# A second block of x loaded and measured ahead of the first projection, in a graph layer kernel on one core

## What was changed

SyncE issues the load of x's second block directly behind the first, ahead of W_down, Wl, Wr and att. VectorE takes the second block's statistics behind the first block's, ahead of the compares of the search, and its factors behind these compares, ahead of the scaling of W_down. The first index steps move ahead of the work on att and on the columns of Wl and Wr. The first block's down projection is issued in two halves on TensorE, with the first small index product between them. No computation is added or left out.

```diff
--- before.py
+++ after.py
@@ -328,11 +328,11 @@
                 sp.dma_start(W_BUFS[i], W[r * 128:r * 128 + 128, :]).then_inc(w_ld[i % 4], 16)
 
             load_rows_of_x(0)
+            load_rows_of_x(1)
             sp.dma_start(wd, W_down.rearrange("(k p) h -> p k h", p=128)).then_inc(ld_wd, 16)
             sp.dma_start(wl, Wl.rearrange("(k p) h -> p k h", p=128)).then_inc(ld_wd, 16)
             sp.dma_start(wr, Wr.rearrange("(k p) h -> p k h", p=128)).then_inc(ld_wd, 16)
             sp.dma_start(att8[:, :], att.rearrange("h d -> (h d)").partition_broadcast(128)).then_inc(ld_wd, 16)
-            load_rows_of_x(1)
             load_rows_of_x(2)
             sp.wait_ge(tab_ready, 1)
             sp.dma_start(edge_tab.rearrange("(p b) w -> p b w", p=PR), tab_sb).then_inc(tab_stored, 16)
@@ -897,16 +897,36 @@
             at.add(v.tensor_copy(rmsw[:, :], ps[3][:, 0:KD]))
             row_stats(0)
             row_factors(0)
+            row_stats(1)
             dve.wait_ge(search_pe, 2)
             for i in range(RK):
                 c = slice(512 * i, min(512 * i + 512, N))
                 last = TT(less[:, c], ps[5 + i][0:PR, 0:c.stop - c.start], nrow[0:PR, c], ALU.is_lt)
             last.then_inc(search_dve, 1)
             at.wait()
+            row_factors(1)
             dve.wait_ge(ld_wd, 64)
             for k in range(KD):
                 last = TS(wd[:, k, :], wd[:, k, :], rmsw[:, k:k + 1], None, ALU.mult)
             last.then_inc(wd_ready, 1)
+
+
+            dve.wait_ge(search_pe, 3)
+            v.memset(ix[:, 2, T:], float(E))
+            v.tensor_copy(ix[:, 2, 0:T], ps[3][0:PR, 0:T]).then_inc(search_dve, 1)
+            dve.wait_ge(search_dve, 2)
+            first = ix[:, 2, 0:T]
+
+            def floor_div(to, a, d, margin, w):
+                at.link(TS(ix[:, w, 0:T], a, 1.0 / d, -margin, ALU.mult, ALU.add))
+                at.link(TS(to, ix[:, w, 0:T], RNE, -RNE, ALU.add, ALU.add))
+
+            floor_div(ix[:, 4, 0:T], first, G, 0.45, 3)
+            at.link(STT(ix[:, 5, 0:T], ix[:, 4, 0:T], -float(G), first, ALU.mult, ALU.add))
+            at.link(TS(ix[:, 5, 0:T], ix[:, 5, 0:T], 0.5, None, ALU.is_gt))
+            dve.wait_ge(search_pe, 4)
+            at.link(TT(ix[:, 6, 0:T], ps[3][0:PR, 16:16 + T], first, ALU.is_gt))
+            TT(ix[:, 7, 0:T], ix[:, 5, 0:T], ix[:, 6, 0:T], ALU.mult).then_inc(search_dve, 1)
             TS(att2[:, :], att8[:, :], NEG_SLOPE, None, ALU.mult)
             at.link(TS(att8[:, :], att8[:, :], 1.0 - NEG_SLOPE, None, ALU.mult))
             for i, w in enumerate((wl, wr)):
@@ -914,26 +934,6 @@
                 last = RED(wlin[:, :, H * i:H * i + H], heads_view(tmpX), AXX, ALU.add)
                 at.link(last)
             dve.sem_inc(wlin_ready)
-
-
-            dve.wait_ge(search_pe, 3)
-            v.memset(ix[:, 2, T:], float(E))
-            v.tensor_copy(ix[:, 2, 0:T], ps[3][0:PR, 0:T]).then_inc(search_dve, 1)
-            dve.wait_ge(search_dve, 2)
-            first = ix[:, 2, 0:T]
-
-            def floor_div(to, a, d, margin, w):
-                at.link(TS(ix[:, w, 0:T], a, 1.0 / d, -margin, ALU.mult, ALU.add))
-                at.link(TS(to, ix[:, w, 0:T], RNE, -RNE, ALU.add, ALU.add))
-
-            floor_div(ix[:, 4, 0:T], first, G, 0.45, 3)
-            at.link(STT(ix[:, 5, 0:T], ix[:, 4, 0:T], -float(G), first, ALU.mult, ALU.add))
-            at.link(TS(ix[:, 5, 0:T], ix[:, 5, 0:T], 0.5, None, ALU.is_gt))
-            dve.wait_ge(search_pe, 4)
-            at.link(TT(ix[:, 6, 0:T], ps[3][0:PR, 16:16 + T], first, ALU.is_gt))
-            TT(ix[:, 7, 0:T], ix[:, 5, 0:T], ix[:, 6, 0:T], ALU.mult).then_inc(search_dve, 1)
-            row_stats(1)
-            row_factors(1)
             at.link(TT(ix[:, 8, 0:T], ix[:, 4, 0:T], ix[:, 5, 0:T], ALU.add))
             dve.wait_ge(search_pe, 5)
             at.add(v.memset(ix[:, 9, 0:T], 0.0))
@@ -1356,13 +1356,15 @@
                         last = nc.tensor.transpose(ps[(4 * b + j) % 3][:, c * PR:c * PR + PR], wraw[0:PR, j // 2, at_c:at_c + 128], ident[0:PR, 0:PR])
                     last.then_inc(xT_pe, 1)
 
-            def hidden(b):
-                pe.wait_ge(xT_act, 4 * b + 4)
-                pe.wait_ge(hT_act, b)
-                for h in range(2):
+            def hidden(b, halves=range(2)):
+                if halves[0] == 0:
+                    pe.wait_ge(xT_act, 4 * b + 4)
+                    pe.wait_ge(hT_act, b)
+                for h in halves:
                     last = chain(ps[4][:, h * BR:h * BR + BR].rearrange("p (t r) -> p t r", t=2),
                                  [(wd[:, k, h * 128:h * 128 + 128], xnT[b][:, :, k, :]) for k in range(KD)])
-                last.then_inc(hT_pe, 1)
+                if halves[-1] == 1:
+                    last.then_inc(hT_pe, 1)
 
             def left_right(b):
                 pe.wait_ge(hT_act, b + 1)
@@ -1390,9 +1392,10 @@
                 last = chain(ps[3][0:PR, t:t + 1], [(less[:, nodes], onesb[:, 0:1])] + [(passed_row[:, k, nodes], row_len[:, 0:1]) for k in range(RK)])
             last.then_inc(search_pe, 1)
             pe.wait_ge(wd_ready, 1)
-            hidden(0)
+            hidden(0, (0,))
             pe.wait_ge(search_dve, 2)
             chain(ps[3][0:PR, 16:16 + T], [(shiftA, ix[:, 2, 0:T]), (shiftB, ix[:, 2, 1:T + 1])]).then_inc(search_pe, 1)
+            hidden(0, (1,))
             pe.wait_ge(search_dve, 3)
             mm(ps[3][0:PR, 32:32 + T], before, ix[:, 7, 0:T], start=True, stop=True)
             mm(ps[3][0:PR, 48:48 + T], ones[0:PR, 0:PR], ix[:, 7, 0:T], start=True, stop=True).then_inc(search_pe, 1)
```

More of the change, by code:

```diff
@@ L909, in _ @@
             last.then_inc(wd_ready, 1)
[L910 to L916, removed]
             dve.wait_ge(search_pe, 3)
@@ L934, in _ @@
             TT(ix[:, 7, 0:T], ix[:, 5, 0:T], ix[:, 6, 0:T], ALU.mult).then_inc(search_dve, 1)
-            row_stats(1)
-            row_factors(1)
+            TS(att2[:, :], att8[:, :], NEG_SLOPE, None, ALU.mult)
+            at.link(TS(att8[:, :], att8[:, :], 1.0 - NEG_SLOPE, None, ALU.mult))
+            for i, w in enumerate((wl, wr)):
+                at.link(TT(tmpX, w, att2[:, None, :].to_broadcast([128, 2, HID]), ALU.mult))
+                last = RED(wlin[:, :, H * i:H * i + H], heads_view(tmpX), AXX, ALU.add)
+                at.link(last)
+            dve.sem_inc(wlin_ready)
             at.link(TT(ix[:, 8, 0:T], ix[:, 4, 0:T], ix[:, 5, 0:T], ALU.add))
```

## What the kernel has to compute

```python
xn = _layernorm(x, axis=-1)
# graph branch
ms = jnp.mean(jnp.square(xn), axis=-1, keepdims=True)
h = (xn * jax.lax.rsqrt(ms + EPS) * rms_w) @ W_down        # 1024 -> 256
xl = (h @ Wl).reshape(n, H, D)                             # 256 -> 4 heads of 64
xr = (h @ Wr).reshape(n, H, D)
msg = xl[src] + xr[dst]
act = jnp.where(msg > 0, msg, NEG_SLOPE * msg)
e = jnp.einsum('ehd,hd->eh', act, att)
# softmax of e over the edges with the same dst, then the weighted sum of xl[src], @ W_up
```

## The kernel as it stood

| | before |
|---|---|
| median of 3 runs | 1219.62 us (1218.81 to 1220.53) |
| the profiled execution's own time | 1220.42 us |
| its span in the profile | 1218.6 us |
| PE (TensorE) busy | 1071.5 us (88%) |
| DVE (VectorE) busy | 755.1 us (62%) |
| ACT (ScalarE) busy | 617.8 us (51%) |
| POOL (GpSimd) busy | 592.5 us (49%) |
| chain that ended last | PE 46%, POOL 25%, issue 12%, DVE 10%, DMA 4% |

### One profiled run, no edit

One profiled execution on the slowest core, in us unless ns is written; L12 is line 12 of the kernel. 1 busy time (PEld: TensorE's weight loads), 2 busy tenths in 40 slices (PEclk: granted clock), 3 DMA queues, 4 the chain that ended last, 5 costly groups with the idle time before them and its releaser, 6 DMA issues.

```text
span 1218.6 us, 12570 instructions
## 1 busy us (share of the span) xinstructions
PE 1071.5 (88%) x3366; PEld 600.3 (49%) x3366; DVE 755.1 (62%) x1128; ACT 617.8 (51%) x2204; POOL 592.5 (49%) x585
## 2 busy tenths in 40 slices
PE   6898488999888998998799887877999989999995
PEld 4787244554444544544354444334566546444442
DVE  6641788798888888986977975667455440211111
ACT  1445687797877978778688876214000000111110
POOL 0376777777777777777777730050000041222210
PEclk9898788999999999998899997988999989999998
DMA  9767345544444344436885555623333212322221
GB/s 214 242 206 256 108 146 159 162 115 134 119 126 127 110 127 127 128 109 206 277 267 165 170 138 173 202 109 101 111 118 112 57 39 80 103 87 87 86 85 45
DMA packets 77423, 168.56 MB, mean 138 GB/s; under 512 B 23220, under 2 KB 39804, under 8 KB 77355
## 3 DMA queue, kind: packets, MB, share of 16 engines
q0 software_dynamic: 40448, 87.71, 25.7%
q1 hardware_dynamic: 36349, 79.53, 20.1%
q10 hardware_dynamic: 558, 0.52, 0.1%
HBM read 134.89 MB, written 34.32 MB: 139 GB/s over the span
## 4 chain that ended last, share of the span: by engine, by line
PE 46%; POOL 25%; issue 12%; DVE 10%; DMA 4%; DVEq 1%; ACT 1%; ACTq 0%; POOLq 0%
PE ps L1336 34%; POOL arena L488 22%; PE ps L1448 5%; DMA XR<-xr_tab,nidx 3%; POOL XR L492 3%; PE ps L1534 2%; DVE arena L1013 1%; DVE arena L1014 1%; DVE sc L1015 1%; PE ps L1564 1%; DVEq L1105 1%; PE ps L1523 1%; PE ps L1344 1%; DVE arena L1031 1%; PE ps L1356 1%
## 5 line engine op out<-in xcount | busy, mean ns | idle before, releaser
L488 POOL DMA_INDIRECT arena<-xl_tab,TAB x420 | 408.4, 972 | 132.7 <-issue 124.3
L1448 PE MATMUL ps<-WT,blk 128*125 128x512 f32 x960 | 422.1, 594 | 1.5 <-ACT WT L585 1.2
L655 ACT ACTIVATE arena<-arena,sc 128x64 f32<-128x64 f32 x1680 | 405.5, 333 | 1.4
L1448 PEld LDWEIGHTS ps<-WT,blk 128*125 128x125 f32 x960 | 180.7, 189 | 215.4 <-issue 210.9
L1336 PE MATMUL ps<-WT,blk 128*125 (+3 forms) x632 | 249.0, 549 | 8.3 <-DVE arena L1234 3.3
L1336 PE MATMUL ps<-arena,ident 128*128 128x256 f32 x420 | 122.7, 450 | 66.0 <-DVE arena L1031 66.0
L1336 PEld LDWEIGHTS ps<-WT,blk 128*125 128x125 f32 x632 | 115.0, 189 | 129.0 <-issue 121.6
L1336 PEld LDWEIGHTS ps<-arena,ident 128*128 128x128 f32 x420 | 94.0, 228 | 106.5 <-issue 69.9
L1013 DVE TENSOR_TENSOR arena<-arena,ps 128x2560 f32<-128x2560 f32 x42 | 118.5, 2821 | 1.4
L1014 DVE SCALAR_TENSOR_TENSOR arena<-arena,ps 128x2560 f32<-128x2560 f32 x42 | 118.5, 2820 | 1.4
L1015 DVE TENSOR_REDUCE sc<-arena 128x40 f32<-128x2560 f32 x42 | 118.4, 2820 | 1.4
(11 more groups left out here) (289 smaller groups left out, 1012.0 us busy)
## 6 DMA issues: line engine op xcount, KB each, us to landing
blk<-xnT_d SPq DMA_DIRECT2D x20, 500.0 KB, 6.6
WT<-in_L_ffn_w_dram SPq DMA_DIRECT2D x4, 2048.0 KB, 17.0
arena<-xl_tab,TAB POOLq DMA_INDIRECT x420, 2.8
o_d<-oo SPq DMA_DIRECT2D x40, 128.0 KB, 1.9
xnT_d<-WT SPq DMA_DIRECT2D x5, 1000.0 KB, 7.0
q_d<-wraw SPq DMA_DIRECT2D x10, 500.0 KB
arena<-q_d SPq DMA_DIRECT2D x10, 500.0 KB
arena<-in_x_dram SPq DMA_DIRECT2D x10, 500.0 KB
```

Source lines behind the costliest of these rows:

```text
L488: g.indirect_dma_start(XL[:, r, j, :], None, xl_tab[:, :], bass.IndirectOffsetOnAxis(TAB[:, q, j:j + 1], 0)).then_inc(xl_here[r], 16)
L655: last = a.mul(m, m, sc[:, r, j, h:h + 1])
L1448: last = mm(ps[n % 3][0:PR, :], XB[i % 2][:, c, :], wt[:, w, c, half], start=c == 0, stop=c == KD - 1)
```

## Measured

Run time stayed within half a per cent, down by 0.43%.

| | before | after |
|---|---|---|
| median of 5 runs | 1219.62 us (1218.44 to 1220.53) | 1213.7 us (1212.55 to 1216.29) |
| the profiled execution's own time | 1220.42 us | 1216.12 us |
| its span | 1218.6 us | 1214.3 us |

The ratio is 0.9957, with a 95% interval of 0.994 to 0.9974: faster by 0.43%, or 3.2 to 7.3 us.

The account below looks back on a forecast made before the run. Bound by TensorE, then by gathers that wait for it: projection from 26.3, 7.0 us, two index groups at 0.6, transposes 1.85, ending at 36.4 against 41.5; 1219.6 - 5.1 = 1214.5 us, from 1212.3 to 1218.2.

Parts of the forecast that it names:

- a shift of 5.1 us: First block's down projection, index products and transposes end at 36.4 us, against 41.5 before: 5.1 us off.
- the work on att and the columns: About 3.4 us on VectorE, moved behind the index steps: runs beside the projection's second half, ends about when TensorE does.
- The loads: The weights now load behind x's second block; if they come by 24 us they cost nothing more.
- a late arrival: Weights share DMA engines with the third block, come at about 32: W_down scaled eight microseconds later, kernel about 1222 us.
- the projection's length: First down projection on TensorE: begins at 26.3 us and takes 7.0 us.
- the forecast 36.4: End of the transposes behind the first projection and the two groups of index products, in us; 41.5 before.
- a start too late: Factors and ScalarE's square root behind the compares: W_down scaled, and the projection begun, 1.7 us later, at 26.3.
- index products too long: Two groups of index products around the first projection on TensorE, at 0.6 us each.
- the shift reach the end whole: Behind the first stage the order is the old one, so the whole 5.1 us reaches the kernel's end.

## Looking back

### Why the prediction was right in its mechanism, and its shift 0.7 us too large by the traces

**What was forecast.** 1214.5 us, by a shift of 5.1 us of all work behind the first 40 us; measured were 1213.7 against 1219.62 us, with a ratio of 0.9957 (0.994 to 0.9974). By the traces the shift was 4.4 us, 0.7 less than forecast; by the medians it was 5.9 us, 0.8 more. The interval, 3.2 to 7.3 us, holds all three, so the time cannot say which is nearer; the steps can be judged by the traces, of one execution for each kernel.

**The main cause.** TensorE no longer waits for the second block's normalised rows. Before, VectorE took that block's statistics at 32.5 us, behind a small index product which stood behind the whole first projection, and TensorE had a gap of 4.88 us with slow transposes behind it. After, they are taken at 17.3 us, in a wait that VectorE had anyway, and the left and right products begin at 36.66 instead of 41.34 us. From the projection's start to the left and right products there were 16.5 us before (about 24.8 to 41.34) and 11.1 after (25.55 to 36.66). The small index products and the wait took 6.54 us before (31.61 to 38.15) and 0.72 after, 5.8 less. The transposes took 3.19 and then 1.77 us from their start to that of the next products, 1.4 less, for they had run at a clock of 0.50 behind the wait. Against this stand 1.8 us more for the projection and a start 0.75 us later, so 4.7 us were won.

With the load, statistics and factors alone moved ahead the kernel was faster, at a ratio of 0.997 (0.9953 to 0.9987). With the new order of the index steps and the projection in halves alone it was not (1.0004, 0.9983 to 1.0024), though the index product then ran at 27.6 us.

**Where the halves and the order come in.** The forecast said that the work on att and the columns, moved behind the index steps, would end about when TensorE does. That held (it ended at 35.0 us, the projection at 34.7), but only thanks to the halves: with the projection whole again, the moved work began at 35.3 us, the index steps behind it were late, TensorE stood ahead of the second projection, and the ratio was 0.9999 (0.9982 to 1.0016). The new order without the halves therefore costs about what the early statistics win. The early statistics do not need either of them; with both the left and right products begin 2.8 us earlier (36.66 against 39.43) than with the statistics alone, but half of that is a projection that began 1.42 us later there, with weights that came late. The ratios, 0.9957 and 0.997, have intervals that overlap, so what order and halves add to early statistics in the end is not settled. Early statistics with the halves in the old order were not run.

**The loads.** The forecast let the weights come by 24 us behind x's second block, with a late arrival as the way to a slower kernel. In the changed kernel VectorE did not wait for them at all at 23.31 us. With the same order of loads it waited until 24.72 us in the kernel with the load and statistics alone, and until 23.87 in one with added products on TensorE. So they come just in time, or late by 0.5 to 1.4 us. The other way round the order matters much: in the changed kernel with x's second block again behind the weights that block landed at 24.2 instead of 17.3 us, VectorE stood 6.94 us, and the kernel was slower than before (1.0028, 1.0014 to 1.0043).

The Trainium skill's page "DMA: Bandwidth & Descriptors" (section "Queues, rings and completion order") says that each DMA engine takes the descriptors of a ring in their order; the trace agrees, with the landing of x's block moved by 6.9 us by its place among the issues alone.

**The step that was off: the projection's length.** The forecast had it begin at 26.3 and last 7.0 us with full clock. It began sooner, at 25.55: the factors ahead of the scaling of W_down put that scaling off by 1.00 us (23.31 against 22.31), not by 1.7. And it lasted longer, where the forecast had no term for the clock: the first half took 5.33 us, the equal second half 3.62. Ahead of it TensorE stood 0.46 us, had some 2.5 us of products one column wide and then stood 0.61 us; the granted clock, 1.00 before, was 0.50 (1.2 GHz) from 27 to 29 us. With a product of 128 columns added ahead of each group of small ones, the clock stayed at 1.00 and the first half took 3.79 us together with three small products; the projection, delayed by 2.3 us, was followed by the left and right products only 0.58 us late. That puts the cost of the fall at about 1.7 us. The Trainium skill's page "TensorE: Matmul & The Clock Gate" (section "What's actually happening") tells of a gate that sets half or full clock by how busy the engine was of late; the trace agrees: the clock was 0.50 behind the one-column products with their stands, and 1.00 where dense products were added among them and no stand followed.

The one-column products alone are not the cause. Before the change the same ones ran without a stand on either side, and the clock stayed at 1.00 through the whole projection. Whether the added products helped by their work or by closing the stand is not separated.

From start to start the sum then reads: the projection began 0.75 us sooner than assumed. Its halves took 5.17 us (25.55 to 30.72) and 3.45 us (31.08 to 34.53), together 1.62 more than the 7.0. The small index products took 0.36 us twice instead of 0.6 twice, and the transposes 1.77 instead of 1.85. So the left and right products came at 36.66 us instead of the forecast 36.4. That this is only 0.3 us off is in part luck, as a start too late and index products too long in the forecast made up for most of a projection too short. These products had begun at 41.34 before, not at the 41.5 that the forecast took (the end of the transposes, which the next products overlap). That is 4.68 us, and not 5.1. Another 0.3 us went at the third block. VectorE, which had waited 2.72 us there for the index products, now came to them a third of a microsecond after they were done, as its own small steps ahead of them ended later, and took that block's statistics at 43.33 instead of 47.72 us: 4.39 us of shift.

**Everything behind.** The forecast let the shift reach the end whole. It did, as far as it was read: 4.38 us at 77.52 us (the last block's products), 4.33 at the gather issued at 1038.83 us, 4.3 at the end of the span. That these agree is worth less than it looks, as each is one execution: in the other kernels the shift at the end differed from that at the last block's products by 0.1 to 1.4 us, and with x's second block loaded behind the weights by 3.4 (86.34 against 81.90 us there, 1226.4 against 1218.6 us at the end). That the medians differ by 5.9 us and not 4.4 is within the interval; the runs of the changed kernel lie between 1212.55 and 1216.29, and the profiled one is 1216.12. No cause was found for the rest, and none is claimed.

### What to carry to other kernels

Look for a wait in an engine's list that stands ahead of work whose data is there or could be: the gap it makes may show on another engine, some 5 us later. Move the load together with the work that reads it, for the statistics moved without their load made the kernel slower than it had been (1.0028). A reorder that puts work ahead of a dependent chain has to be priced with that chain behind it: here it took nothing away only because the chain's own product was let through between the halves of a long product run.

### What was not expected of the hardware

The granted clock fell to 0.50 after a stretch of some 2.5 us of one-column products, which the profile counts as busy, with stands of only 0.46 us ahead of it and 0.61 us behind it. The fall cost about 1.7 us in the dense products that followed. Before the change the same stretch had no stand on either side, and the clock stayed at 1.00. An added product of 128 columns in each of the groups kept it at 1.00 too, but in the traces cost 0.58 us more than it gave.
